# Zero-point term of a quantized linear layer: from one VectorE instruction to ScalarE and GpSimd, with a new order of all steps

## What was changed

The zero-point term is no longer made and added by one VectorE instruction. A new step FG on ScalarE writes shift_r times the row sum into one new buffer, shifted (128 x 512, float32), and FS, now on GpSimd, adds that buffer to X after the bias. There is one such buffer, so FG of a tile waits for FS of the tile before it in the list. The order of all steps, PLAN, is new as well; here are its ends in both versions and all of the code.

```diff
@@ -90,142 +90,147 @@
 PLAN = [
...
-    ("PV", 14, 1), ("NA", 14), ("NX", 14), ("ST", 15, 0), ("EX", 15, 0), ("MK", 15, 0), ("OS", 0, 0), ("F", 4, 1, 1),
-    ("FS", 4, 2, 0), ("ST", 15, 1), ("NB", 14), ("DH", 3, 0, 0), ("TL", 4, 2, 0), ("F", 4, 2, 0), ("DL", 3, 0, 0),
-    ("EX", 15, 1), ("MK", 15, 1), ("FD", 4, 1, 1), ("NO", 4, 2, 1), ("PV", 15, 0), ("DH", 3, 1, 0), ("FD", 4, 2, 0),
-    ("OS", 2, 0), ("OS", 1, 0), ("PV", 15, 1), ("NA", 15), ("T", 4, 2, 1), ("NX", 15), ("NB", 15), ("DH", 3, 0, 1),
-    ("DL", 3, 0, 1), ("WO", 3, 0, 0), ("TH", 4, 2, 1), ("WO", 3, 0, 1), ("DL", 3, 1, 0), ("DH", 3, 1, 1),
-    ("TL", 4, 2, 1), ("OD", 3, 0), ("LN", 4, 3, 0), ("NO", 4, 3, 0), ("DL", 3, 1, 1), ("WO", 3, 1, 0), ("WO", 3, 1, 1),
-    ("BA", 4, 2, 1), ("FS", 4, 2, 1), ("OD", 3, 1), ("RS", 4, 3, 0), ("BA", 4, 3, 0), ("T", 4, 3, 0), ("TH", 4, 3, 0),
-    ("F", 4, 2, 1), ("LN", 4, 3, 1), ("TL", 4, 3, 0), ("F", 4, 3, 0, 0), ("RW", 4, 3, 0), ("FS", 4, 3, 0),
-    ("RS", 4, 3, 1), ("FD", 4, 2, 1), ("NO", 4, 3, 1), ("RW", 4, 3, 1), ("FD", 4, 3, 0, 0), ("OS", 3, 0, 0),
-    ("OS", 1, 1), ("T", 4, 3, 1), ("OS", 2, 1), ("TH", 4, 3, 1), ("TL", 4, 3, 1), ("F", 4, 3, 0, 1), ("F", 4, 3, 1, 0),
-    ("F", 4, 3, 1, 1), ("BA", 4, 3, 1), ("FS", 4, 3, 1), ("FD", 4, 3, 0, 1), ("OS", 3, 0, 1), ("FD", 4, 3, 1, 0),
-    ("OS", 3, 1, 0), ("FD", 4, 3, 1, 1), ("OS", 3, 1, 1),
...
+    ("DL", 2, 0, 1), ("NX", 13), ("FS", 4, 1, 1), ("NB", 13), ("WO", 2, 1, 1), ("EX", 14, 1), ("WO", 2, 0, 1),
+    ("OD", 2, 1), ("PV", 14, 0), ("LN", 4, 2, 1), ("MK", 14, 1), ("ST", 15, 0), ("OD", 2, 0), ("LN", 4, 2, 0),
+    ("F", 4, 1, 0), ("EX", 15, 0), ("RS", 4, 2), ("PV", 14, 1), ("FD", 4, 1, 0), ("NO", 4, 2, 1), ("ST", 15, 1),
+    ("MK", 15, 0), ("NA", 14), ("F", 4, 1, 1), ("EX", 15, 1), ("NX", 14), ("NB", 14), ("NO", 4, 2, 0), ("MK", 15, 1),
+    ("T", 4, 2, 1), ("FD", 4, 1, 1), ("DH", 3, 0, 0), ("PV", 15, 0), ("TH", 4, 2, 1), ("BA", 4, 2, 0), ("PV", 15, 1),
+    ("FG", 4, 2, 0), ("DL", 3, 0, 0), ("OS", 1, 1), ("DH", 3, 1, 0), ("T", 4, 2, 0), ("NA", 15), ("FS", 4, 2, 0),
+    ("OS", 1, 0), ("WO", 3, 0, 0), ("OS", 0, 0), ("NX", 15), ("NB", 15), ("BA", 4, 2, 1), ("DL", 3, 1, 0),
+    ("DH", 3, 0, 1), ("TH", 4, 2, 0), ("DL", 3, 0, 1), ("TL", 4, 2, 1), ("FG", 4, 2, 1), ("WO", 3, 0, 1),
+    ("TL", 4, 2, 0), ("DH", 3, 1, 1), ("FS", 4, 2, 1), ("WO", 3, 1, 0), ("DL", 3, 1, 1), ("OD", 3, 0),
+    ("LN", 4, 3, 0), ("NO", 4, 3, 0), ("RS", 4, 3, 0), ("WO", 3, 1, 1), ("F", 4, 2, 0), ("OD", 3, 1), ("BA", 4, 3, 0),
+    ("LN", 4, 3, 1), ("NO", 4, 3, 1), ("T", 4, 3, 0), ("RW", 4, 3, 0), ("FD", 4, 2, 0), ("RS", 4, 3, 1),
+    ("F", 4, 2, 1), ("TH", 4, 3, 0), ("FG", 4, 3, 0), ("TL", 4, 3, 0), ("FS", 4, 3, 0), ("T", 4, 3, 1),
+    ("FD", 4, 2, 1), ("F", 4, 3, 0, 0), ("TH", 4, 3, 1), ("RW", 4, 3, 1), ("BA", 4, 3, 1), ("FG", 4, 3, 1),
+    ("F", 4, 3, 0, 1), ("TL", 4, 3, 1), ("FD", 4, 3, 0, 0), ("FS", 4, 3, 1), ("F", 4, 3, 1, 0), ("FD", 4, 3, 0, 1),
+    ("OS", 3, 0, 0), ("F", 4, 3, 1, 1), ("OS", 2, 0), ("FD", 4, 3, 1, 0), ("OS", 2, 1), ("OS", 3, 0, 1),
+    ("FD", 4, 3, 1, 1), ("OS", 3, 1, 0), ("OS", 3, 1, 1),
 ]
@@ -350,6 +355,7 @@
         XT_hi = sb("XT_hi", [P, 3, KT, S], F32R)
         XT_lo = sb("XT_lo", [P, 3, KT, S], F32R)
         bias_f = sb("bias_f", [P, C], F32)
+        shifted = sb("shifted", [P, C], F32)
         bias_o = sb("bias_o", [P, C], F32)
         wo1 = sb("wo1", [P, C], F32)
         table = sb("table", [P, 2, S], F32)
@@ -602,6 +608,12 @@
                         pool.wait_ge(done["NO"], upto("NO", s, b, t))
                     nc.gpsimd.tensor_tensor(X[:, b, t], X[:, b, t], (bias_o if s == 1 else bias_f)[:], ALU.add
                                             ).then_inc(done[k], 1)
+                elif k == "FS":
+                    s, b, t = st[1:]
+                    n = nth[("FG", *st[1:])]
+                    pool.wait_ge(done["FG"], n + 1)
+                    pool.wait_ge(done["BA"], upto("BA", s, b, t))
+                    nc.gpsimd.tensor_tensor(X[:, b, t], X[:, b, t], shifted[:], ALU.add).then_inc(done[k], 1)
                 elif k == "WL":
                     m, part = st[1], slice(2 * st[2], 2 * st[2] + 2)
                     pool.wait_ge(done["WH"], upto("WH", *st[1:]))
@@ -690,6 +702,20 @@
                     for reader in xt_before[tr]:
                         act.wait_ge(done[reader[0]], upto(*reader))
                     copy(xt_half(XT_hi, tr), blocks(bank(bank_of[tr]))).then_inc(done[k], 1)
+                elif k == "FG":
+                    s, b, t = st[1:]
+                    n = nth[st]
+                    act.wait_ge(done["DS"], 1)
+                    if n == 0:
+                        act.wait_ge(loaded["zs",], 32)
+                    if n:
+                        act.wait_ge(done["FS"], n)
+                    if (s, b) == SCALED_LATE:
+                        act.wait_ge(done["RW"], upto("RW", s, b, t))
+                    else:
+                        act.wait_ge(done["NO"], upto("NO", s, b, t))
+                    nc.scalar.activation(shifted[:], shift_r[:], ACT.Identity,
+                                         scale=row_sum[:, s // 2 - 1, b, t:t + 1]).then_inc(done[k], 1)
                 elif k == "DH":
                     b, t, piece = st[1:]
                     act.wait_ge(done["NB"], last_of(*[("NB", KT * b + m) for m in range(KT)[PIECES[piece]]]))
@@ -858,14 +884,6 @@
                     dve.wait_ge(done["AI"], upto("AI", b))
                     nc.vector.scalar_tensor_tensor(X[:, b, t], bank(bank_of["WA", b, t]), inv_a[:, b % 2, t:t + 1],
                                                    X[:, b, t], ALU.mult, ALU.add).then_inc(done[k], 1)
-                elif k == "FS":
-                    s, b, t = st[1:]
-                    dve.wait_ge(done["BA"], upto("BA", s, b, t))
-                    dve.wait_ge(done["DS"], 1)
-                    if (s, b) == SCALED_LATE:
-                        dve.wait_ge(done["RW"], upto("RW", s, b, t))
-                    nc.vector.scalar_tensor_tensor(X[:, b, t], shift_r[:], row_sum[:, s // 2 - 1, b, t:t + 1],
-                                                   X[:, b, t], ALU.mult, ALU.add).then_inc(done[k], 1)
                 elif k == "FD":
                     s, b, t = st[1:4]
                     cols = columns(st, 4)
```

## The program it belongs to

```python
x = x + attn_a(layernorm(x), Wqkv, bqkv, Wo, bo)      # s = 1: one head of 128, no mask
x = x + ffn(layernorm(x), qweight, scale, zero, bias)  # s = 2: int4 linear layer
x = x + attn_b(layernorm(x), wq, wk, wv, wo)           # s = 3: 32 heads of 16, rotary, causal
x = x + ffn(layernorm(x), qweight, scale, zero, bias)  # s = 4: the same linear layer again
# ffn: weight = (w_int - zero) * scale, one zero and one scale per output column
#      out = einsum('bsi,oi->bso', input, weight) + bias
```

## Where the time went without the edit

| | before |
|---|---|
| time, median of 3 (lowest to highest) | 264.36 us (263.91 to 264.41) |
| span of the profiled execution | 264.1 us |
| TensorE matmul busy | 252.9 us (96%) |
| VectorE busy | 227.8 us (86%) |
| GpSimd busy | 182.2 us (69%) |
| ScalarE busy | 142.5 us (54%) |
| chain that ended last, by engine | PE 75%, DVE 8%, POOL 6%, issue 3%, DMA 3%, ACT 2% |

### One profiled run, no edit

One profiled execution on the slowest core, in us unless ns is written; L12 is line 12 of the kernel. 1 busy time (PEld: TensorE's weight loads), 2 busy tenths in 40 slices (PEclk: granted clock), 3 DMA queues, 4 the chain that ended last, 5 costly groups with the idle time before them and its releaser, 6 DMA issues.

```text
span 264.1 us, 6363 instructions
## 1 busy us (share of the span) xinstructions
PE 252.9 (96%) x2292; PEld 212.5 (80%) x2292; DVE 227.8 (86%) x416; ACT 142.5 (54%) x237; POOL 182.2 (69%) x226
## 2 busy tenths in 40 slices
PE   5899999999998999999999999999999999999993
PEld 1887888898988897987898799888778887777683
DVE  1769989767989999998889789999999899887896
ACT  3566898654355535547352558663336566266340
POOL 3156899999997847889759697467477664563371
PEclk9799999999999999999999999999999999999999
DMA  6999930502571855467028436653435625100204
GB/s 179 320 361 387 385 121 2 119 0 62 121 176 37 191 142 136 109 142 155 9 79 199 88 92 156 123 143 100 126 101 143 122 62 122 43 30 16 81 0 159
DMA packets 29110, 33.93 MB, mean 128 GB/s; under 512 B 4056, under 2 KB 20632, under 8 KB 29080
## 3 DMA queue, kind: packets, MB, share of 16 engines
q1 hardware_dynamic: 29080, 33.54, 47.5%
HBM read 25.00 MB, written 8.39 MB: 126 GB/s over the span
## 4 chain that ended last, share of the span: by engine, by line
PE 75%; DVE 8%; POOL 6%; issue 3%; DMA 3%; ACT 2%; SPq 1%; DVEq 0%; POOLq 0%; ACTq 0%
PE psum L961 13%; PE psum L963 11%; PE psum L962 11%; PE psum L1140 9%; PE psum L1125 5%; PE psum L1103 4%; PE psum L1055 4%; PE psum L1056 4%; PE psum L1127 3%; PE psum L985 2%; ACT E L773 2%; PE psum L1101 2%; PE psum L1045 2%; DMA XN<-x_transposed 2%; POOL X L603 2%
## 5 line engine op out<-in xcount | busy, mean ns | idle before, releaser
L630 POOL TENSOR_SCALAR_AFFINE_SELECT E<-E 128x512 f32<-128x512 f32 x64 | 40.4, 656 | 36.4 <-ACT E L773 36.2
L773 ACT ACTIVATE E<-psum 128x1536 f32<-128x1536 f32 x32 | 46.3, 1448 | 30.6 <-PE psum L1140 16.3
L910 DVE TENSOR_REDUCE nmax<-psum 128x4 f32<-128x512 f32 (+1 forms) x64 | 59.4, 945 | 1.9 <-PE psum L1103 1.8
L961 PE MATMUL psum<-XT_lo,wb_hi 128*128 128x256 f32 x128 | 37.5, 293 | 0.9 <-DVE XT_lo L836 0.9
L962 PE MATMUL psum<-XT_hi,wb_lo 128*128 128x256 f32 x128 | 36.1, 282 | 0.0
L963 PE MATMUL psum<-XT_hi,wb_hi 128*128 128x256 f32 x128 | 36.1, 282 | 0.0
L961 PE MATMUL psum<-wb_lo,XT_hi 128*128 128x256 f32 (+1 forms) x96 | 32.6, 340 | 0.1
L637 ACT ACTIVATE parts<-SH 128x512 bf16<-128x512 f32 x32 | 19.8, 626 | 21.8 <-POOL SH L623 12.6
L963 PE MATMUL psum<-wb_hi,XT_hi 128*128 128x256 f32 (+1 forms) x96 | 30.6, 319 | 0.0
L962 PE MATMUL psum<-wb_hi,XT_lo 128*128 128x256 f32 (+1 forms) x96 | 30.6, 319 | 0.0
L1103 PE MATMUL psum<-QK 128*128 128x128 bf16 x256 | 28.9, 220 | 0.2 <-DVE nmax L910 0.2
(11 more groups left out here) (119 smaller groups left out, 671.8 us busy)
## 6 DMA issues: line engine op xcount, KB each, us to landing
qk_parts<-parts SPq DMA_DIRECT2D x16, 384.0 KB, 2.8
QK<-qk_parts SPq DMA_DIRECT2D x32, 192.0 KB
QK<-qk_parts SPq DMA_DIRECT2D x32, 128.0 KB
X<-L_attn_a_x SPq DMA_DIRECT2D x8, 256.0 KB, 6.6
QK<-qk_parts SPq DMA_DIRECT2D x32, 64.0 KB
out<-X SPq DMA_DIRECT2D x6, 256.0 KB, 2.2
wb_raw<-L_attn_b_wk SPq DMA_DIRECT2D x1, 1024.0 KB, 10.6
wb_raw<-L_attn_b_wv SPq DMA_DIRECT2D x1, 1024.0 KB, 11.8
```

Source lines behind the costliest of these rows:

```text
L630: last = nc.gpsimd.affine_select(out=e, in_=e, compare_op=ALU.is_ge, fill=0.0, base=0, pattern=[[0, GH], [1, P]], channel_multiplier=-1)
L773: nc.scalar.activation(E[:, n % 2], bank(3, 3), ACT.Exp, scale=float(HD) ** -0.5).then_inc(done[k], 1)
L910: nc.vector.tensor_reduce(nmax[:, u % 2, g::NG, t], (bank(1, 2) if t else bank(0)).rearrange("p (h k) -> p h k", h=GH), AX, ALU.max, negat ...
L961: nc.tensor.matmul(out_, stat[0], mov[1], start=first, stop=False)
```

## Timing with the edit

The edit cost 6.3% of the run time.

The changed kernel takes 281.45 us (median of 4 runs, 279.98 to 281.86) against 264.32 us: a ratio of 1.0632, 95% interval 1.0588 to 1.0676, that is 17.1 us slower. The span of the profiled execution is 279.6 us against 264.1 us, 15.5 us more; the profiled execution of the kernel before had a granted clock of 0.93 in its first 24 us, which cost it about 1.7 us of clock (an estimate, 0.07 x 24).

A forecast was written before the change was run, and what follows sets the result against it. The prediction took TensorE to bound the kernel, busy 252.9 of 264.1 us. From 264.36 us it took 1.3 us for the tail and 0.6 us for a freer VectorE, giving 262.4 us, 8 in 10 between 259.8 and 265.2.

The forecast's parts named there:

- TensorE bounds the kernel, its work is unchanged, so the middle can only give back gaps.: Middle 216 us of the span: TensorE idles only 2.8 us there; a freer VectorE was estimated to return 0.6 us.
- VectorE loses 16 x 742 ns = 11.9 us and comes to 216 us.: VectorE's busy time: the change takes 16 instructions of 742 ns from it, 11.9 us, leaving 216 us.
- GpSimd comes to 203 us, ScalarE to 155 us, both below TensorE.: Busy times after 16 adds (20.8 us) go to GpSimd and 16 products (12.9 us) to ScalarE, still below TensorE.
- GpSimd's adds as the danger, 266.4 us.: Rival: adds queue with causal masks; a tenth of 20.8 us lands on TensorE, tail gains nothing: 266.4 us; slower 0.24.
- The tail gives 1.3 us.: Last 24 us, VectorE's end run: moved instructions and the new order together were counted as saving 1.3 us.
- The exchange of work: VectorE's end run: two zero-point instructions leave, 1.5 us; one more FD comes in, two adds' worth, 1.4 us.
- The gain of 1.9 us from an earlier start: Tail: one more F ahead of the last scaling and adds moves VectorE's start there up by about 1.9 us.
- The sum.: Whole kernel: 264.36 us less 1.3 for the tail and 0.6 for the middle, given as 262.4 us.

## Looking back

### Why the prediction was wrong

The forecast was 262.4 us, with 259.8 to 265.2 as its range; the kernel takes 281.45 us. The main cause is the new order of steps, not the moved work. With the new order alone, and the zero-point term left on VectorE, the kernel took 281.84 us, against 263.93 us for the kernel before beside it.

How the order costs that. VectorE instructions with two inputs in SBUF and GpSimd's instructions on SBUF hold each other up when they meet. The old order mostly kept them apart, or let them meet where nothing waited. The new one lets them meet often: the subtractions and products that feed the attention took 1031, 620, 1079 and 471 ns on average where they took 740, 485, 654 and 330, 11.3 us more in all. GpSimd lost too: its causal masks (64 instructions) took 731 ns instead of 656, the longest 2092 instead of 1119. In one place a VectorE subtraction that started 0.08 us after a 2.40 us GpSimd subtraction lasted 2.74 us instead of 0.53, and TensorE stood for 2.4 us behind it.

The Trainium skill has this as a rule: the page "SBUF — State Buffer", section "SBUF: two separate sides", says that VectorE and GpSimd share a pair of ports as an exclusive lock, which a VectorE instruction with two SBUF inputs needs against a GpSimd one that reads SBUF, and that whichever starts first gets the pair while the other blocks. The trace agrees that one blocks the other: 2.74 us for that one, and no growth (681 to 680 ns) for the 24 subtractions that read one input from PSUM. On which of the two blocks, it agrees there, by the recorded starts, and not in another place: the mask of 2092 ns started 0.06 us ahead of four such VectorE instructions in a row, and it was the mask that was held up.

With three of VectorE's kinds replaced by instructions of one SBUF input, the changed kernel fell by 10.8 us to 270.67 us, no mask took over 662 ns, and the kernel before did not move (264.22 us). So about 11 of the 17 us are collisions. Some 1.7 us of them probably come by way of the clock: the mean granted clock was 0.993 or 0.994 in all four executions of the changed kernel and 0.998 to 1.000 in all four with those three kinds replaced.

The other 6 to 8 us stay when those three kinds are replaced, with the work moved (270.67 us) and without (271.63 us). In both traces TensorE then waits longest, once it has started, for the transfers that bring stacked Q and K and the row maxima: 6.9 and 5.5 us, where the trace before shows no such wait. Another 2.1 and 1.7 us lie earlier, between 24 and 50 us of the span; between 20 and 32 us two subtractions with two SBUF inputs still take 1.43 us each instead of 0.68, and one product 1.73 us instead of 0.66. That the rest comes from the order is shown by these runs. What it consists of is not: the waits are read from the traces and no step was moved to try them, and some of the rest may be collisions that the replacement left in place.

Point by point:

- **TensorE bounds the kernel, its work is unchanged, so the middle can only give back gaps.** This is the step that failed. A busy share of 96% says how well the old order hid every dependency, not that any order would. The new order replaced the whole list of steps, and the prediction priced it at nothing outside the tail. TensorE's idle time went from 11.2 to 23.9 us.
- **VectorE loses 16 x 742 ns = 11.9 us and comes to 216 us.** It lost them and came to 230.8 us, since the durations of other instructions were taken as fixed. The subtractions and products that feed the attention grew by 11.3 us, and two subtractions and one product ahead of the attention by 2.6 us. With instructions of one SBUF input in place of the former there was no growth, beside the same work on GpSimd.
- **GpSimd comes to 203 us, ScalarE to 155 us, both below TensorE.** The sums nearly held: 204.3 us and 151.5 us (the new ScalarE step takes 717 ns, not 806).
- **GpSimd's adds as the danger, 266.4 us.** In the old order the load does cost time, and more than the 2.1 us that were put on it: with GpSimd's adds alone there the kernel took 269.27 us, 5.1 us more. With ScalarE's step as well, in the old order, it took 278.5 us, and TensorE waited 3.3 us for causal masks, which is the way that the prediction named. In the new order the load makes no measurable difference (281.45 us with it, 281.84 without, in two sets of runs), and TensorE's waits for masks come to 0.3 us at most. The rival named the wrong part of the change.
- **The tail gives 1.3 us.** From the start of the last residual add to the end of the last add it took 8.90 us before and 9.70 us after, so 0.8 us more, and the last store took 0.7 us more (2.1 and 2.8 us from that add to the end). The exchange of work came as forecast: two zero-point instructions left VectorE's run (1.5 us), a scaling and its add came in (1.4 us). The gain of 1.9 us from an earlier start did not come. VectorE now pauses 0.31 and 0.28 us for TensorE's products (L1074), where it had no pause before. The timeline after the change, start us and us: L904 is the last residual add, L898 scales a product, L900 adds it to X, and L616 are GpSimd's two zero-point adds of the last sequence.

```profile
267.01 0.69 DVE L904 TENSOR_TENSOR X<-X,psum 128x512 f32<-128x512 f32 x1 [0.60 <-PE psum L981]
...
268.95 0.70 DVE L898 TENSOR_TENSOR psum<-psum,scale_r 128x512 f32<-128x512 f32 x1 [0.31 <-PE psum L1074]
...
270.67 1.29 POOL L616 TENSOR_TENSOR X<-X,shifted 128x512 f32<-128x512 f32 x1 [0.24 <-ACT shifted L717]
...
271.26 0.70 DVE L898 TENSOR_TENSOR psum<-psum,scale_r 128x512 f32<-128x512 f32 x1 [0.28 <-PE psum L1074]
...
273.52 1.29 POOL L616 TENSOR_TENSOR X<-X,shifted 128x512 f32<-128x512 f32 x1
...
276.29 0.42 DVE L900 TENSOR_TENSOR X<-X,psum 128x256 f32<-128x256 f32 x1
```

The profile's chain runs through the first of these GpSimd adds, which ends at 271.96, just before VectorE's add at 271.99. But VectorE's own scaling ends at 271.96 as well, so the add on GpSimd held nothing up there. Of the 15.5 us of the span, 14.0 had come before the last residual add (267.01 against 253.05).

- **The sum.** The terms of the tail, 1.5 and 1.9 less 1.4 us, make 2.0 us, and 1.3 were counted without a reason for the rest; 264.36 - 1.3 - 0.6 is 262.46, so 262.5 us. Beside a miss of 19 us both are small.

### What to carry to other kernels

Where a change rewrites the order of all steps of a tightly packed kernel, price the order first: run the new order with the old work, and the old order with the new work, before any sum over moved instructions. Here a busy share of 96% on the first engine was the result of the order and no protection against a new one. When VectorE and GpSimd both work in SBUF, compare the mean duration of VectorE's groups with two SBUF inputs with the shortest of their form: in these traces the difference was time lost to GpSimd. It costs only where something waits behind it: in the old order one such group averaged 740 ns against a shortest of 628, and replacing the three kinds gained nothing (264.22 us), while in the new order it gained 10.8 us.

### What the runs showed of the hardware

- The hold-up works both ways. A VectorE subtraction whose shortest is 0.53 us took 2.74 us beside one GpSimd subtraction of 2.40 us; a GpSimd mask whose shortest is 0.63 us took 2.09 us beside four VectorE instructions with two SBUF inputs in a row.
- It takes scalar_tensor_tensor as well as tensor_tensor: 728 to 2423 ns in the new order, 730 to 761 ns in the old one. bn_stats and the 32 x 32 transpose from SBUF (674 and 434 ns), and tensor_tensor with one input in PSUM (680 ns), were not held up.
- Right after TensorE had stood for 1.5 and 0.95 us within 3 us, the granted clock was 0.53 and 0.61 for 4 us, about 1.7 us of TensorE's time. In the runs with the new order alone, the three executions at a mean granted clock of 0.993 or 0.994 took 281.82 to 282.80 us and the one at 1.000 took 280.58 us. That the pause is what brings the clock down was not tried by itself.
